# Writing out the steps of an image pair and rotating the PSUM bank pairs over them, in a DCT and six-step ODE kernel

## What was changed

The four looped steps of a group and the five of the last group are written out in the program on TensorE, ScalarE, VectorE and GpSimd, so `s` is a number there. With it known, the bank pair of a convolution's pair is `(1 + s + phase + k) % 3` in place of a table that is the same for each step, and TensorE waits for the evacuation three pairs back at each place, where the table had 1, 4, 4, 3 in phase 3. A step has 16 pairs, so the bank pairs stand one further on in each next step.

```diff
-PAIR_BANKS = ((0, 1, 2, 0), (1, 2, 0, 1), (2, 0, 1, 2), (2, 0, 1, 2))
-PAIR_LAG = ((3, 3, 3, 3), (3, 3, 3, 3), (3, 3, 3, 3), (1, 4, 4, 3))
+PAIR_LAG = 3
+
+def pair_bank(s, phase, k):
+    return (1 + s + phase + k) % 3
...
             with pool.Fori(0, GROUPS - 1) as g:
-                with pool.Fori(0, HALVES) as s:
+                for s in range(HALVES):
                     step(g, s, MID)
                 step(g, 4, FOUR)
                 step(g, 5, FIVE)
-            with pool.Fori(0, STEPS - 1) as s:
+            for s in range(STEPS - 1):
                 step(GROUPS - 1, s, LAST_MID)
             step(GROUPS - 1, 5, LAST)
...
-            def evacuate(slot, conv, phase, k, c):
+            def evacuate(slot, conv, s, phase, k, c):
                 act.wait_ge(pair_done, NP * c + k + 1)
-                at = 2 * BANK * PAIR_BANKS[phase][k]
+                at = 2 * BANK * pair_bank(s, phase, k)
...
-            def convolve(slot, conv, phase, c, sets, between=None, first=False):
+            def convolve(slot, conv, s, phase, c, sets, between=None, first=False):
...
                         if not first:
-                            pe.wait_ge(evac_done, NP * c + k + 1 - PAIR_LAG[phase][k])
+                            pe.wait_ge(evac_done, NP * c + k + 1 - PAIR_LAG)
                         elif k == NP - 1:
                             pe.wait_ge(evac_done, 1)
-                        elif k == 2:
+                        elif k == 1:
                             pe.wait_ge(x1_done, NBATCH * HALVES + 1)
...
-                    conv_phase(slot, conv, c, PAIR_BANKS[phase][k], what, k,
+                    conv_phase(slot, conv, c, pair_bank(s, phase, k), what, k,
                                {n: e for (j, n), e in between.items() if j == i}, ready)
```

More of the change, by code:

```diff
@@ L721, in _ @@
             for k in range(NP):
-                evacuate(0, 0, 3, k, 0)
+                evacuate(0, 0, -1, 3, k, 0)
                 if k == 1:
@@ L756, in step @@
                     start_state(0, SLOTS * (g + 1), NPOST * (posts_before(g, 4, FOUR) + POSTS[FOUR].index((IZ, 0)) + 1))
-                evacuate(1, 0, 0, 0, c)
+                evacuate(1, 0, s, 0, 0, c)
                 act.wait_ge(post_done, posted(Z1, 0))
@@ L760, in step @@
                 activate(0, Z1, 1)
-                evacuate(1, 0, 0, 1, c)
+                evacuate(1, 0, s, 0, 1, c)
                 activate(0, Z1, 2)
-                evacuate(1, 0, 0, 2, c)
-                evacuate(1, 0, 0, 3, c)
+                evacuate(1, 0, s, 0, 2, c)
+                evacuate(1, 0, s, 0, 3, c)
                 activate(0, Z1, 3)
@@ L771, in step @@
                     start_state(1, SLOTS * (g + 1) + 1, posted(IZ, 1))
-                evacuate(0, 1, 1, 0, c)
+                evacuate(0, 1, s, 1, 0, c)
                 act.wait_ge(post_done, posted(Z1, 1))
@@ L776, in step @@
                 activate(1, Z1, 1, False)
-                evacuate(0, 1, 1, 1, c)
+                evacuate(0, 1, s, 1, 1, c)
                 activate(1, Z1, 2, False)
                 squares(0, 1, c, sq + 1)
-                evacuate(0, 1, 1, 2, c)
+                evacuate(0, 1, s, 1, 2, c)
                 activate(1, Z1, 3, False)
-                evacuate(0, 1, 1, 3, c)
+                evacuate(0, 1, s, 1, 3, c)
                 squares(0, 2, c, sq + 2)
@@ L790, in step @@
                     set_bias(0, s + 1 if kind != FIVE else 0, sets + 1)
-                evacuate(1, 1, 2, 0, c)
+                evacuate(1, 1, s, 2, 0, c)
                 squares(1, 0, c, sq + 4)
@@ L795, in step @@
                     state_part(0, 1, False)
-                evacuate(1, 1, 2, 1, c)
+                evacuate(1, 1, s, 2, 1, c)
                 if kind != LAST:
@@ L799, in step @@
                 squares(1, 1, c, sq + 5)
-                evacuate(1, 1, 2, 2, c)
-                evacuate(1, 1, 2, 3, c)
+                evacuate(1, 1, s, 2, 2, c)
+                evacuate(1, 1, s, 2, 3, c)
                 squares(1, 2, c, sq + 6)
@@ L820, in step @@
                 copied(0)
-                evacuate(0, 0, 3, 0, c)
+                evacuate(0, 0, s, 3, 0, c)
                 state_part(1, 0, True)
@@ L824, in step @@
                 state_part(1, 1, True)
-                evacuate(0, 0, 3, 1, c)
+                evacuate(0, 0, s, 3, 1, c)
                 copied(2)
                 state_part(1, 2, True)
-                evacuate(0, 0, 3, 2, c)
+                evacuate(0, 0, s, 3, 2, c)
                 copied(3)
-                evacuate(0, 0, 3, 3, c)
+                evacuate(0, 0, s, 3, 3, c)
                 state_part(1, 3, True)
@@ L836, in _ @@
             with act.Fori(0, GROUPS - 1) as g:
-                with act.Fori(0, HALVES) as s:
+                for s in range(HALVES):
                     step(g, s, MID)
@@ L840, in _ @@
                 step(g, 5, FIVE)
-            with act.Fori(0, STEPS - 1) as s:
+            for s in range(STEPS - 1):
                 step(GROUPS - 1, s, LAST_MID)
@@ L1371, in _ @@
             with dve.Fori(0, GROUPS - 1) as g:
-                with dve.Fori(0, HALVES) as s:
+                for s in range(HALVES):
                     step(g, s, MID)
@@ L1564, in _ @@
             pe.wait_ge(set_done, 1)
-            convolve(0, 0, 3, 0, 1, {(6, 0): lambda: statistics(1, IZ, HALVES + 2, pre_done, 4)}, first=True)
+            convolve(0, 0, -1, 3, 0, 1, {(6, 0): lambda: statistics(1, IZ, HALVES + 2, pre_done, 4)}, first=True)
             statistics(1, IY, HALVES + 3, isq_done, 3)
@@ L1596, in step @@
                     between[5, 0] = lambda: statistics_of(IZ, 1)
-                convolve(1, 0, 0, conv_at(g, s, 0), sets, between)
+                convolve(1, 0, s, 0, conv_at(g, s, 0), sets, between)
                 between = {(1, 8): lambda: statistics_of(Z1, 1)}
@@ L1603, in step @@
                     between[5, 0] = lambda: statistics_of(IY, 0)
-                convolve(0, 1, 1, conv_at(g, s, 1), sets + 1, between)
+                convolve(0, 1, s, 1, conv_at(g, s, 1), sets + 1, between)
                 between = {(1, 3): lambda: statistics_of(Z2, 0)}
@@ L1608, in step @@
                     between[6, 0] = lambda: statistics_of(IY, 1)
-                convolve(1, 1, 2, conv_at(g, s, 2), sets + 1, between)
+                convolve(1, 1, s, 2, conv_at(g, s, 2), sets + 1, between)
                 if kind == LAST:
@@ L1620, in step @@
                     between[8, 0] = lambda: statistics_of(IZ, 0)
-                convolve(0, 0, 3, conv_at(g, s, 3), sets + 2, between)
+                convolve(0, 0, s, 3, conv_at(g, s, 3), sets + 2, between)
             with pe.Fori(0, GROUPS - 1) as g:
-                with pe.Fori(0, HALVES) as s:
+                for s in range(HALVES):
                     step(g, s, MID)
@@ L1627, in _ @@
                 step(g, 5, FIVE)
-            with pe.Fori(0, STEPS - 1) as s:
+            for s in range(STEPS - 1):
                 step(GROUPS - 1, s, LAST_MID)
```

## What the kernel has to compute

```python
def odefunc(t, y):
    h = relu(group_norm(y, gn1_w, gn1_b))        # 32 groups of one channel
    h = concat_conv(t, h, conv1_w, conv1_b)      # 3x3, t as an extra channel
    h = relu(group_norm(h, gn2_w, gn2_b))
    h = concat_conv(t, h, conv2_w, conv2_b)
    return group_norm(h, gn3_w, gn3_b)

x = x + dct2(_gn(x))                             # y = Dh x Dw^T for each channel
y = _gn(x)
for t in (0, 1/6, ..., 5/6):
    y = y + (1/6) * odefunc(t, y)
out = x + y
```

## Baseline

| what | value |
|---|---|
| time, median of 3 runs | 3929.45 us (3923.02 to 3934.27) |
| the profiled execution: its time, its span | 3909.36 us, 3907.5 us |
| granted TensorE clock, mean | 0.912 |
| busy TensorE (PE) | 3088.8 us, 79% |
| busy VectorE (DVE) | 2692.2 us, 69% |
| busy ScalarE (ACT) | 2493.3 us, 64% |
| busy GpSimd (POOL) | 771.4 us, 20% |
| matmuls of the convolutions (L1426), idle ahead of those that read `ha` | 345.7 us, of that 194.0 released by ScalarE's evacuation L651 |

### Profiler output for the unedited kernel

The page is one execution under the profiler, slowest core; times in us unless marked ns, Lnnn a source line. Parts: engine busy times, 40 slices in busy tenths (PEclk is TensorE's granted clock), DMA queues, the critical chain, the costliest instruction groups (busy, mean ns, idle before and its releaser), DMA issues.

```text
span 3907.5 us, 148776 instructions
## 1 busy us (share of the span) xinstructions
PE 3088.8 (79%) x61716; PEld 2534.1 (65%) x61716; DVE 2692.2 (69%) x6177; ACT 2493.3 (64%) x3867; POOL 771.4 (20%) x1405
## 2 busy tenths in 40 slices
PE   3587788787887887887887888887888887888884
PEld 3566666666676666666666666666666666677773
DVE  6576676667767767676767677767676776767783
ACT  0465568556676667766676566856668665687774
POOL 4022211222122221222212222122211222111111
PEclk7799989989899998999989999889998999999997
DMA  3300023111331131312303213031131211321113
GB/s 79 75 19 19 19 52 86 43 43 43 60 85 43 43 80 24 85 48 80 60 2 96 74 44 60 19 109 43 44 60 44 85 43 43 60 62 50 53 44 100
DMA packets 368749, 217.32 MB, mean 56 GB/s; under 512 B 353152, under 2 KB 353520, under 8 KB 366064
## 3 DMA queue, kind: packets, MB, share of 16 engines
q1 hardware_dynamic: 368112, 207.63, 21.2%
HBM read 104.85 MB, written 77.07 MB: 47 GB/s over the span
## 4 chain that ended last, share of the span: by engine, by line
PE 25%; issue 24%; ACT 19%; DVE 17%; POOL 10%; DMA 1%; SPq 1%; DVEq 0%; POOLq 0%; ACTq 0%
PE cps L1426 20%; ACT z L651 7%; ACT z L681 6%; POOL xn L550 5%; DVE y L1077 3%; ACT hb L680 3%; POOL m L540 2%; PE dps L1534 2%; DVE bni L1114 1%; PE dps L1542 1%; DVE ha L1073 1%; SPq L432 1%; ACT unread_z L671 1%; DVE bn L1122 1%; POOL small L497 1%
## 5 line engine op out<-in xcount | busy, mean ns | idle before, releaser
L1426 PE MATMUL cps<-ha,w 64*64 64x392 f16 (+1 forms) x27648 | 1470.6, 358 | 345.7 <-ACT z L651 194.0
L1426 PEld LDWEIGHTS cps<-ha,w 64*64 64x64 f16 x27648 | 1101.3, 113 | 591.8 <-issue 398.2
L651 ACT ACTIVATE z<-cps,bias_now 128x784 f32<-128x784 f32 (+2 forms) x1056 | 765.1, 740 | 1010.0 <-PE cps L1426 1005.0
L1426 PE MATMUL cps<-hb,w 64*64 64x392 f16 x27648 | 1299.3, 338 | 12.6 <-DVE hb L1073 7.8
L1426 PEld LDWEIGHTS cps<-hb,w 64*64 64x64 f16 x27648 | 1067.7, 109 | 148.5 <-issue 18.3
L497 POOL TENSOR_TENSOR small<-small,half 128x1 f32<-128x1 f32 x304 | 167.7, 552 | 1949.0 <-DVE small L1004 1363.1
L1103 DVE BATCH_NORM_STATS2 bnt<-z 128x6 f32<-128x392 f32 (+1 forms) x768 | 389.6, 550 | 133.7 <-ACT z L651 133.7
L1073 DVE TENSOR_TENSOR ha<-z,ha 128x784 f16<-128x784 f32 x384 | 373.0, 971 | 103.6 <-ACT z L681 100.0
L1073 DVE TENSOR_TENSOR hb<-z,hb 128x784 f16<-128x784 f32 x384 | 375.1, 977 | 92.9 <-ACT z L681 80.8
L681 ACT ACTIVATE z<-y,small 128x784 f32<-128x784 f32 x320 | 326.3, 1031 | 119.8 <-DVE small L1060 119.8
L681 ACT ACTIVATE z<-z,small 128x784 f32<-128x784 f32 x384 | 396.1, 1031 | 0.0
(11 more groups left out here) (161 smaller groups left out, 2631.4 us busy)
## 6 DMA issues: line engine op xcount, KB each, us to landing
xa<-x_dram SPq DMA_DIRECT2D x128, 196.0 KB, 5.0
y<-xa SPq DMA_DIRECT2D x16, 1568.0 KB, 7.5
y_dram<-y SPq DMA_DIRECT2D x128, 196.0 KB, 4.7
xs<-in_x_dram SPq DMA_DIRECT2D x31, 784.0 KB, 9.9
x_dram<-x1s SPq DMA_DIRECT2D x30, 784.0 KB, 5.9
fin<-y_dram SPq DMA_DIRECT2D x30, 784.0 KB, 9.4
fin<-x_dram SPq DMA_DIRECT2D x28, 784.0 KB, 8.3
out_dram<-fin SPq DMA_DIRECT2D x28, 784.0 KB, 4.4
```

The costliest lines, as they stand in the source:

```text
L651: return nc.scalar.activation(dst, src, ACT.Identity, bias=bias_now[parts, conv:conv + 1], **more)
L1426: return pe.matmul(dst, w[hin * 64:(hin + 1) * 64, kx, a, wl, :], src[:, :, 0:NA], start=(what == "X" and n == 0), stop=(what == "Y" and n ...
```

## Measured

The edit saved 3.3% of the run time.

| what | before | changed |
|---|---|---|
| time, median | 3929.2 us (3923.02 to 3934.27, 4 runs) | 3799.14 us (3794.59 to 3802.42, 4 runs) |
| ratio | | 0.9669, 95% interval 0.9651 to 0.9687 |
| span of the profiled execution | 3907.5 us | 3800.6 us |
| mean granted TensorE clock | 0.912 | 0.925 |

The changed kernel is 130 us faster between medians; the two profiled executions, from which all rows are read, lie 107 us apart.

The account below looks back on a forecast made before the run. The prediction took a loop of dependences through TensorE's convolutions and the ScalarE and VectorE work between them as the bound. Gains of 73, 28 and 14 us, less 15, plus 5, took 3929 to 3825 us, range 3765 to 3885.

Parts of the forecast that it names:

- the shorter lag: Ahead of phase 3: 28 looped steps at 2.6 us, 7 sixth steps at 2, 12 others at 2.3; 115 us.
- writing the steps out: Loops over steps: costs nothing by itself, as at about 65 bytes each every executed instruction is already fetched anew.
- Its strongest rival: Fetching unlooped streams stalls TensorE or ScalarE, 3.5 us in each of 41 steps, leaving about 3960 us; slower had 0.06.
- what VectorE absorbs: Some 15 us taken off the 115 us sum for gains that VectorE's filler work absorbs.
- the clock: About 5 us added to the gain for less TensorE time at the low clock.
- The first part of the reasoning: Looped steps, ahead of phase 3: VectorE's second low part ends the wait, which shrinks by 2.6 us, not 6.6.
- the statistics do move forward: Statistics matmul behind phase 3's start: moves from 1900.40 to about 1897.8, input ready by 1896.9, so the gain is kept.

## Afterwards

### Why the prediction came out near the time and was wrong in its sum

The prediction was 3825 us, with a range of 3765 to 3885; the change measured 3799.14 us against 3929.2, 130 us less. The number fell in the range with one term too large and another missing, and that the two errors work against each other is luck: the shorter lag was priced at 105 us and writing the steps out at nothing. (A step has four convolutions, phases 0 to 3. In the first seven groups its kinds are MID 0 to 3, which also carry DCT work, FOUR and FIVE; in the last group they are five LAST_MID steps and LAST.)

**The main cause.** Most of the gain, 76 to 96 of the 130 us, comes from writing the steps out on TensorE, which removes a taken branch at the end of 21 MID steps and of 4 of the last group. Writing out all steps with the old bank table took 3826.18 us against 3921.9 (ratio 0.9761), writing out on TensorE alone 3835.83 (0.978), and the changed kernel with the old one-pair lag put back 3845.49 (0.9822). In the trace each such branch on TensorE lasts 3.3 to 4.1 us, and there are about 2.8 us of idle time ahead of the next step's first matmul; the same branch on ScalarE, VectorE and GpSimd lasts under 0.1 us, and the next record follows within 0.3 us. That idle time is 59 us in 21 steps and 12 in the last group. The rest of the gain lies in phase 0 as well, behind the branch: it ran in 15.6 us on average before (first matmul to last, MID 1 to 3) and in 14.0 after, as 13 us of idle time ahead of its fourth X piece went, and as TensorE was at a granted clock of 0.50 (1.2 of 2.4 GHz) for 3.3 us of it before, behind the idle stretch, and for none after. The times of whole phases in MID 1 to 3, from the end of one convolution to the end of the next, show what each part of the change did (mean of 21 steps, in brackets the time at the low clock, us):

| phase | before | written out, old lags | changed |
|---|---|---|---|
| 0 | 19.3 (3.3) | 14.9 (0) | 14.9 (0) |
| 1 | 16.8 (1.1) | 17.1 (1.0) | 17.7 (2.3) |
| 2 | 14.3 (0) | 14.3 (0) | 14.3 (0) |
| 3 | 32.7 (6.8) | 32.9 (7.2) | 32.0 (6.8) |
| step | 83.1 | 79.1 | 78.8 |

The Trainium skill, Runtime: NRT & Kernel Launch, section Instruction fetch mechanics, says that a taken branch whose target is not in the current two-page window forces a fetch of the target page by DMA before execution can go on, and gives TensorE's instruction memory as 2048 instructions and that of most engines as 512. The trace agrees in that a step has about 2650 TensorE instructions here (127347 records in 48 steps) and 70 to 220 on VectorE, ScalarE and GpSimd, and only TensorE's branch stalls at the end of a step. The records of the DMA queue for instructions (q8) fit too: in each of the kernel's 31 taken TensorE branches exactly one packet of 16 KB starts, 0.9 to 2.0 us after the branch has begun, and the branch ends 1.3 to 1.6 us after that packet. In the changed kernel each of the six branches left holds two such packets, and lasts 5.4 to 5.6 us. No run changed the fetch alone, so that the branch waits for these packets is read from their times and not shown by an experiment.

**The missing step.** The prediction held that writing out is neutral, since the instruction queues carry about 65 bytes for each instruction that is run and so fetch all of them in any case. The reading was right (67 bytes after), the conclusion wrong: the traffic is the same, but the 21 + 4 places where TensorE stood behind a taken branch are gone, and straight code shows no such stall. Its strongest rival, that unlooped code stalls on fetching, had the sign the wrong way round. (Its sum is off too: 3.5 us in 41 steps are 144 us, which on top of 3825 gives about 3968, not 3960, and 33 steps are looped, not 41.) The page of the kernel before had part of the clue: of the 88.8 us of idle time ahead of the convolution matmuls that the list of waits puts down to "issue" (nothing that the profile shows ended it), 37 lie ahead of phase 3 and belong to the short lag, but 50 lie at the start of steps and groups and in the phase behind it, and another 33.8 us there stand under `rim_now`. A single look at the start of a looped step would have shown 2.8 us with nothing to wait for; the prediction looked at phase 3 alone. It also did not see the price that remains: the branch of the loop over groups went from 3.8 to 4.5 us to 5.4 to 5.6.

**The term that was too large.** For the shorter lag the sum had 115 us, less 15 for what VectorE absorbs and plus 5 for the clock, 105. It is worth 36 to 60 us behind the written-out steps, and 58 us where it was done with the loops kept (the short lag moved from phase 3 to the step's start, 3864.06 us, ratio 0.9862). The first part of the reasoning held: the wait ahead of phase 3 is ended by VectorE's second low part, not by the evacuation two pairs later, and fell by 2.3 us (2.6 predicted) in MID steps and wholly in FOUR, FIVE and the last group. What failed is that the gain would last. Mean idle time of TensorE over the seven groups, and over steps 1 to 4 of the last one, in us:

| TensorE idle ahead of | before | written out, old lags | changed |
|---|---|---|---|
| phase 0, MID 1 to 3 | 2.8 | 0 | 0 |
| phase 3, MID 1 to 3 | 6.6 | 6.6 | 4.3 |
| second DCT batch behind it, MID 1 to 3 | 2.5 | 2.5 | 3.1 to 3.4 |
| phase 3, FOUR | 2.0 | 2.0 | 0 |
| Z2 statistics behind it, FOUR | 0 | 0 | 1.5 |
| phase 3, FIVE | 1.7 | 1.7 | 0 |
| Z2 statistics behind it, FIVE | 0 | 0 | 0.5 |
| phase 0, FIVE | 0 | 0 | 1.1 |
| phase 0, LAST_MID | 3.0 | 0 | 0 to 1.2 |
| Z1 statistics behind it, LAST_MID | 0 | 3.1 to 3.2 | 3.2 |
| phase 3, LAST_MID | 2.2 | 2.3 | 0 |
| Z2 statistics behind it, LAST_MID | 0 | 0 | 1.6 |

In FOUR and the last group the statistics matmul (Z1 is that of the first convolution's result, Z2 of the second's) is next in TensorE's order and waits for the squares: TensorE arrives earlier and stands there. The last group as a whole won 4.3 us, with 2.2 us saved at five places and 3.0 at four; with the old lags and the steps written out it had won 7.9 us (one profiled execution each), so there the longer lag gained nothing. Only in FOUR did most of what the lag saved last: that step took 67.9 us before and with the old lags, and 65.7 in the changed kernel.

In a MID step the statistics do move forward, as predicted, but VectorE takes them up 1.0 us after TensorE began them in place of 0.4, since it is busy with the low part of `ha` (a 0.98 us instruction that starts 0.11 us after the statistics matmul); so the wait for the DCT bank grows by 0.6 to 0.9 us. The work behind that wait then runs at the low clock: the third X piece in 3.3 us on average (3.0 to 3.9), not 2.2. In MID 1 to 3 TensorE had a lead of 3.1 us at the end of the first Y piece, counted from the end of phase 2, and of 0.8 us at the start of the second (17.3 against 14.3, then 24.0 against 23.2 us). Of the 2.3 us lost, 0.7 are the longer wait and 1.6 the slower work, 1.1 of it in the third X piece. The short-lag kernel has one stretch of 6.8 us at 0.50 in phase 3, the changed kernel two of 3.4 us, the first behind the idle stretch ahead of the phase, the second at the third X piece: the low time of the phase is not less, it is split. And of the 0.9 us by which phase 3 is shorter than with the old lags, phase 1 of the next step gives back 0.6, with 2.3 us at the low clock in place of 1.0.

**What stayed open.** Moving the second DCT batch into the third X piece took the changed kernel to 3730.86 us, but the lag was worth 49 us there (3779.97 with the short lag back), so the loss does not hang on where that batch stands. And two kernels with the short lag and written-out steps that differ in the bank table and in the lags of the pairs behind the first measured 3826.18 and 3845.49 us, with like waits and 623 and 676 us at the low clock; why was not found. Four runs of the one kernel with TensorE alone written out spread from 3824 to 3849 us, the faster at the higher clock, so part of such a difference can be between runs.

Ahead of the first group the profiled execution of the changed kernel is 8.9 us shorter than that of the kernel before, with nearly the same waits and 66 us at the low clock in place of 96; that is no part of the change.

### What to carry to other kernels

When loops are written out, price each engine's taken branch from the trace. Compare the idle time ahead of the first instruction behind a loop end with the same place elsewhere, above all on the engine with the most instructions per round, and keep its code straight first. When a wait on the bottleneck engine is shortened, follow its queue to the next wait that other engines end, since what is won may be spent there: here 2.3 us became 0.8 within one phase. A short lag that a bank rotation can't avoid may be put where the engine stands anyway, as behind a loop end: that took 58 us off without writing anything out.

### What the hardware showed that was not expected

A taken branch on TensorE lasted 3.3 to 4.5 us with a step or group loop of the kernel before, and 5.4 to 5.6 us once the group's code was straight, against 0.08 us when not taken. A 16 KB packet of the instruction queue started in every one of the 31 branches of the kernel before, and two in each of the six of the changed one, and the branch ended 1.3 to 1.9 us after the last of them. On the other engines a branch record is short even where time passes behind it: behind the group loop's branch, of 0.05 to 0.06 us, VectorE's next record came 2.7 to 3.0 us later, and GpSimd's 3.3 to 3.7 us later in the changed kernel and 0.2 before; what that time was spent on no run tells. The list of waits puts the time of such branches down to "issue" or to the latest semaphore (`rim_now` here), as it shows no branches. And shortening TensorE's idle time ahead of phase 3 from 6.6 to 4.3 us did not shorten the low-clock time of that phase in a MID step: one stretch of 6.8 us at a granted clock of 0.50 became two of 3.4.
